# The prologue of a gated attention stack as one block, and its projections as one list of products

## The edit

The first seven blocks become one, the class Prologue. Its loads are issued in the order x first half, identity, x second half, context in two chunks, three weights, mask columns, and then biases and gates, each with its own semaphore. The layer norm is computed for four tiles at a time and applied on ScalarE; two tiles share a PSUM bank for their transposes. The low halves of weights and context are subtracted on GpSimd. The mask is handled as 128 x 16 columns, with its maximum found through a transpose and a small matmul on TensorE, and its row form is a transpose of those columns. The mask's broadcast load of 128 x 2048 is gone. Queries, keys and values form one list of products (Projections) over eight PSUM banks. The same list replaces the three projection blocks at the two later places. The scales of the raw weights on VectorE come at the ninth group of the list.

The functions that it replaces are shown above; of their removed lines only those of the callers are repeated.

```diff
+class TransposedJob:
+
+
+    def __init__(self, w, x, out, n_out, n_tok, bias, order, scratch, factor=1.0, ready=None):
+        self.w, self.x, self.out, self.bias, self.factor = w, x, out, bias, factor
+        self.order, self.scratch, self.ready = order, scratch, ready
+        self.per_entry = n_tok // B
+        self.n_out = n_out
+        self.groups = [(c, h) for c in range(n_out) for h in range(n_tok // BANK)]
+        self.on_scalar = True
+        self.transfers = n_out * B * len(order)
+
+    def part(self, i, part):
+        c, h = self.groups[i]
+        return self.out[part][:, c, h * BANK:(h + 1) * BANK]
+
+    def multiply(self, pe, bank, i):
+        c, h = self.groups[i]
+        w, x = self.w, self.x
+        if self.ready is not None:
+            self.ready(pe, c, h)
+        for k in range(KC):
+            ins = three_terms(pe, bank, w[0][:, k, c * P:(c + 1) * P], w[1][:, k, c * P:(c + 1) * P],
+                              x[0][:, k, h * BANK:(h + 1) * BANK], x[1][:, k, h * BANK:(h + 1) * BANK],
+                              k == 0, k == KC - 1)
+        return ins
+
+    def high(self, act, bank, i):
...
+class Projections:
+
+
+
+    def __init__(self, m, jobs, first_bank=0):
+        self.m, self.first_bank = m, first_bank
+        self.jobs = jobs
+        self.groups = [(job, i) for job in jobs for i in range(len(job.groups))]
+        self.highs = []
+        for job, _ in self.groups:
+            self.highs.append((self.highs[-1] if self.highs else 0) + job.on_scalar)
+
+    def bank(self, g):
+        return self.m.psum[:, (g + self.first_bank) % 8, :]
+
+    def multiply(self, pe, wait_bank=None):
+        m = self.m
+        for g, (job, i) in enumerate(self.groups):
+            if g >= 8:
+
+                pe.wait_ge(m.low_done.sem, m.low_done.at(g - 7))
+            elif wait_bank is not None:
+                wait_bank(pe, (g + self.first_bank) % 8)
+            job.multiply(pe, self.bank(g), i).then_inc(m.products.sem, 1)
+
+    def high(self, act):
+        m = self.m
+        for g, (job, i) in enumerate(self.groups):
+            if job.on_scalar:
+                act.wait_ge(m.products.sem, m.products.at(g + 1))
+                job.high(act, self.bank(g), i).then_inc(m.high_done.sem, 1)
+
+    def low(self, dve, between=None):
+        m = self.m
+        for g, (job, i) in enumerate(self.groups):
+            if between is not None:
+                between(dve, g)
+            if job.on_scalar:
+                dve.wait_ge(m.high_done.sem, m.high_done.at(self.highs[g]))
+            else:
+                dve.wait_ge(m.products.sem, m.products.at(g + 1))
+            job.low(dve, self.bank(g), i).then_inc(m.low_done.sem, 1)
+
+    def store(self, sp):
+        for g, (job, i) in enumerate(self.groups):
+            job.store(self.m, sp, i, g + 1)
+
+    def transfers(self):
+        return 16 * sum(job.transfers for job in self.jobs)
+
+    def close(self):
+        m = self.m
+        m.products.close(len(self.groups))
+        m.low_done.close(len(self.groups))
+        m.high_done.close(self.highs[-1])
+        m.stored.close(self.transfers())
+
+
+def project(m, jobs, on_pool, on_sync=None):
+
+    run = Projections(m, jobs)
     with m.block() as block:
         @block.sync
         def _(sp):
+            run.store(sp)
+
+            sp.wait_ge(m.stored.sem, m.stored.at(run.transfers()))
+            if on_sync is not None:
+                on_sync(sp)
+
+        @block.gpsimd
+        def _(pool):
+            on_pool(pool)
 
         @block.tensor
         def _(pe):
+            run.multiply(pe)
 
         @block.scalar
         def _(act):
+            run.high(act)
 
         @block.vector
         def _(dve):
+            run.low(dve)
+
+    run.close()
+
+
...
+    def queries_ready(self, pe, c, h):
+        m = self.m
+        if c == 0:
+
+            pe.wait_ge(m.x_low.sem, m.x_low.at(2 * h + 2))
+        if c == 0 and h == 0:
+            pe.wait_ge(m.piece_low.sem, m.piece_low.at(1))
+
+    def context_ready(self, pe, c, h):
+        m = self.m
+        if c == 0 and h == 0:
+
+            pe.wait_ge(m.piece_low.sem, m.piece_low.at(3 + len(self.pieces)))
+
+    def load(self, sp, x_source, ident_source, ctx_source, weights, mask_source, others):
+        m = self.m
+        half = TT // 2
+        sp.dma_start(self.res[:, 0:half, :], x_source[:, 0:half, :]).then_inc(m.x_loaded[0].sem, 16)
+        sp.dma_start(self.ident, ident_source).then_inc(m.x_loaded[0].sem, 16)
+        sp.dma_start(self.res[:, half:TT, :], x_source[:, half:TT, :]).then_inc(m.x_loaded[1].sem, 16)
+        for k in range(KC):
+            sp.dma_start(self.ctx_f32[:, k, :], ctx_source[:, k, :]).then_inc(m.staged_ctx[k].sem, 16)
+        for i in range(3):
+            sp.dma_start(self.w_f32[i], weights[i]).then_inc(m.weight_loaded[i].sem, 16)
+        sp.dma_start(self.mask_cols, mask_source).then_inc(m.ctx_loaded.sem, 16)
+        for dst, source in others:
+            sp.dma_start(dst, source).then_inc(m.early.sem, 16)
+
+    def on_tensor(self, pe):
+        m = self.m
+        pe.wait_ge(m.x_loaded[0].sem, m.x_loaded[0].at(32))
+        for p in range(TT // 2):
+
+            pe.wait_ge(m.act_ready.sem, m.act_ready.at(p + 1))
+            for c in range(KC):
+                for t in range(2):
+                    ins = pe.transpose(m.psum[:, p, (2 * c + t) * P:(2 * c + t + 1) * P],
+                                       self.z[:, 2 * p + t, c * P:(c + 1) * P], self.ident)
+            ins.then_inc(m.turned.sem, 1)
+        top_t, top_of, row_t = self.mask_views()
+
+        pe.wait_ge(m.maxima.sem, m.maxima.at(1))
+        pe.transpose(top_t, self.small["part_top"], self.ident).then_inc(m.row_made.sem, 1)
+
+        pe.wait_ge(m.maxed.sem, m.maxed.at(1))
+        pe.wait_ge(m.initial.sem, m.initial.at(1))
+        pe.matmul(top_of, self.small["ones"], self.small["diagonal"], start=True, stop=True)\
+          .then_inc(m.row_made.sem, 1)
+
+        pe.wait_ge(m.negated.sem, m.negated.at(1))
+        pe.transpose(row_t, self.small["coarse_16"].rearrange("p b t -> p (b t)"), self.ident16)\
+          .then_inc(m.row_made.sem, 1)
+
+        def wait_bank(pe, bank):
+            if bank == 7:
+
+                pe.wait_ge(m.finished.sem, m.finished.at(1))
+
+        self.run.multiply(pe, wait_bank)
+
...
+        self.split_order = [("w", 0), ("c", 0), ("c", 1), ("c", 2), ("c", 3), ("w", 1), ("w", 2)]
+        deviation(0)
+        normalise(0)
+        normalise(1)
+        deviation(1)
+        normalise(2)
+        normalise(3)
+        queries_high(0)
+        queries_high(1)
+        weight_high(0)
+        context_high(0)
+        queries_high(2)
+        queries_high(3)
+        context_high(1)
+        context_high(2)
+        context_high(3)
+        weight_high(1)
+        weight_high(2)
+
+        act.wait_ge(m.early.sem, m.early.at(16 * self.others))
+        self.run.high(act)
+        act.activation(self.tanh_g, self.tanh_g, ACT.Tanh)
+
+    def on_pool(self, pool):
+        m = self.m
+        pool.wait_ge(m.x_loaded[0].sem, m.x_loaded[0].at(32))
+        m.pchain.step(pool, pool.memset(self.small["ones"], 1.0))
+        m.pchain.step(pool, pool.tensor_tensor(self.fold, self.ident[:, 0:64], self.ident[:, 64:P], ALU.add))
+        pool.tensor_copy(self.ident16, self.ident).then_inc(m.initial.sem, 1)
+        order = [("w", 0), ("c", 0), ("c", 1), ("c", 2), ("c", 3), ("w", 1), ("w", 2)]
+        for n, (kind, i) in enumerate(order):
+
+            pool.wait_ge(m.piece_high.sem, m.piece_high.at(n + 1))
+            if kind == "w":
+                ins = pool.tensor_tensor(self.w_split[i][1], self.w_f32[i], self.w_split[i][0], ALU.subtract)
+            else:
+                k, h = self.pieces[i]
+                cols = slice(h * ASIDE, (h + 1) * ASIDE)
+                ins = pool.tensor_tensor(self.c_t[1][:, k, cols], self.ctx_f32[:, k, cols],
+                                         self.c_t[0][:, k, cols], ALU.subtract)
+            ins.then_inc(m.piece_low.sem, 1)
+
+        pool.wait_ge(m.piece_low.sem, m.piece_low.at(len(order)))
+        pool.memset(self.values[:, :, :, HEAD_W:], 1.0).then_inc(m.rows_set.sem, 1)
...
+        measure(0)
+        measure(1)
+        centre(0)
+        centre(1)
+        mask_first()
+        queries_low(0)
+        queries_low(1)
+        mask_second()
+        queries_low(2)
+        mask_third()
+        queries_low(3)
+        mask_fourth()
+
+        def between(dve, g):
+            if g == 0:
+
+                dve.wait_ge(m.early.sem, m.early.at(16 * self.others))
+            if g == 8:
+                self.raw_scales(dve)
+
+        self.run.low(dve, between)
+
+    def build(self, loads, mask_store, raw_loads):
+        m = self.m
+        self.others = len(loads[-1])
+        with m.block() as block:
+            @block.sync
+            def _(sp):
+                self.load(sp, *loads)
```

(126 more changed lines are left out.)

244 lines of the change are left out of this document (149 added, 95 removed).

## The program it belongs to

```python
x = x + tanh(g_xattn[0]) * _L0_xattn_ref(_layernorm(x), ctx_1024, mask, ...)
x = x + tanh(g_ffn[0])   * _L0_ffn_ref(_layernorm(x), ...)
x = x + tanh(g_xattn[1]) * _L1_xattn_ref(_layernorm(x), ctx_1024, ...)
x = x + tanh(g_ffn[1])   * _L1_ffn_ref(_layernorm(x), ...)

# inside _L0_xattn_ref: cross attention to the context, then self attention, 16 heads of 16
def _mha(x, ctx, mask, qw, qb, kw, kb, vw, vb):
    q = _split_heads(x @ qw + qb)
    k = _split_heads(ctx @ kw + kb)
    v = _split_heads(ctx @ vw + vb)
    scores = jnp.einsum('bqhd,bkhd->bhqk', q, k) / np.sqrt(D // H)
    scores = scores + mask
    probs = jax.nn.softmax(scores, axis=-1)
    return jnp.einsum('bhqk,bkhd->bqhd', probs, v)
# inside _L1_xattn_ref: 8 heads of 64, q = x @ Wq, k = context @ Wk, v = context @ Wv, no mask
```

## Where the time went without the edit

| what | before |
|---|---|
| time, median of 3 runs | 1313.87 us |
| time of the profiled execution | 1310.78 us |
| its span in the profile | 1309.1 us |
| PE busy | 1079.2 us (82%) |
| DVE busy | 865.4 us (66%) |
| ACT busy | 618.1 us (47%) |
| POOL busy | 472.9 us (36%) |
| projections of the first cross attention | 39.2 to 82.0 us |
| copies out of the self attention's projections | 343.2 to 370.4 us |

### Profiler output for the unedited kernel

How to read it: one execution, slowest core, us unless ns; L and a number is a source line. 1 busy time by engine, 2 the same in 40 slices (tenths; PEclk the granted TensorE clock), 3 DMA queues, 4 the chain that set the end, 5 groups by cost and what they waited for, 6 DMA issues and landing times. The chain is left out here.

```text
span 1309.1 us, 24373 instructions
## 1 busy us (share of the span) xinstructions
PE 1079.2 (82%) x8430; PEld 616.9 (47%) x8430; DVE 865.4 (66%) x1639; ACT 618.1 (47%) x946; POOL 472.9 (36%) x424
## 2 busy tenths in 40 slices
PE   1558999997669998792647898999968999999995
PEld 0231333333223334371435346777754666666663
DVE  5758888874567774777544448999977455644442
ACT  3204777785206566433433348888832234433221
POOL 0048999400059000102443006888102133334342
PEclk9966999998669999896877999999997999999998
DMA  6243111100251110000000333555100144422222
GB/s 225 93 125 112 44 53 44 43 34 1 69 149 38 40 44 9 1 1 1 1 1 1 113 113 123 161 158 168 39 33 9 37 105 108 108 41 42 41 41 57
DMA packets 55872, 85.81 MB, mean 66 GB/s; under 512 B 10112, under 2 KB 37760, under 8 KB 55376
## 3 DMA queue, kind: packets, MB, share of 16 engines
q1 hardware_dynamic: 43280, 55.41, 13.5%
q0 software_dynamic: 12496, 29.10, 9.6%
HBM read 56.44 MB, written 22.71 MB: 60 GB/s over the span
## 5 line engine op out<-in xcount | busy, mean ns | idle before, releaser
L1137 DVE TENSOR_REDUCE part_max<-psum 128x1 f32<-128x512 f32 x256 | 165.2, 686 | 16.0 <-PE psum L1006 13.3
L1111 ACT ACTIVATE probs<-psum,mask_bias 128x1024 f32<-128x1024 f32 x128 | 141.8, 1114 | 45.6 <-PE psum L1015 43.6
L1006 PE MATMUL psum<-k_buf,q_buf 49*128 49x512 f16 x256 | 103.0, 420 | 21.4 <-DMA k_buf<-mask_scr 10.0
L2255 POOL DMA_INDIRECT sums_dram<-weighted_rows,rows_of x39 | 61.8, 1586 | 155.6 <-DVE weighted_rows L2466 150.7
L772 DVE TENSOR_REDUCE neg_max<-psum 128x1 f32<-128x512 f32 x128 | 84.1, 688 | 27.0 <-PE psum L654 23.6
L1015 PE MATMUL psum<-q_buf,k_buf 50*128 50x512 f16 x256 | 97.4, 394 | 1.3 <-ACT probs L1111 1.2
L2391 ACT ACTIVATE hidden_hi<-psum 128x640 f16<-128x640 f32 x47 | 33.1, 704 | 120.4 <-PE psum L2309 120.4
L2453 DVE TENSOR_TENSOR prod<-psum,silu 128x682 f32<-128x682 f32 x47 | 40.8, 869 | 69.1 <-ACT silu L2409 66.0
L186 PE MATMUL psum<-experts,slot_x_hi 128*128 x234 | 83.1, 355 | 2.7 <-issue 2.5
L1408 ACT ACTIVATE xt_hi<-psum 128x512 f16<-128x512 f32 x128 | 70.3, 595 | 29.1 <-PE psum L1370 28.9
L1038 PE MATMUL psum<-probs,v_buf 128*32 128x256 f32 x1024 | 82.5, 395 | 1.0 <-ACT probs L1111 0.6
(11 more groups left out here) (437 smaller groups left out, 2967.4 us busy)
## 6 DMA issues: line engine op xcount, KB each, us to landing
z<-in_moe POOLq DMA_DIRECT2D x18, 512.0 KB, 4.0
z<-in_moe SPq DMA_DIRECT2D x9, 512.0 KB, 3.5
k_scr<-k_t_hi SPq DMA_DIRECT2D x16, 256.0 KB
v_buf<-values SPq DMA_DIRECT2D x16, 256.0 KB, 2.4
k_buf<-k_scr SPq DMA_DIRECT2D x32, 128.0 KB, 3.0
k_scr<-k_t_lo SPq DMA_DIRECT2D x12, 256.0 KB
k_buf<-k_scr SPq DMA_DIRECT2D x32, 96.0 KB
z<-in_moe POOLq DMA_DIRECT2D x6, 468.0 KB, 3.7
```

What stands on the lines that cost most here:

```text
L1006: pe.matmul(candidate_bank(h), q_buf[rows, r % bufs, t * P:(t + 1) * P], k_buf[rows, r % bufs, c * BANK:(c + 1) * BANK], start=True, stop= ...
L1111: act.activation(probs[:, u % 4, :, :], score_banks(u), ACT.Exp, bias=bias, scale=scale).then_inc(m.probs.sem, 1)
L1137: dve.tensor_reduce(part_max[:, r % 2, h, t, c:c + 1], candidate_bank(h), AX.X, ALU.max).then_inc(m.maxed.sem, 1)
```

## Measured

The edit saved 2.9% of the run time.

The changed kernel takes 1274.82 us (median of 4 runs, 1272.05 to 1279.34) against 1314.48 us for the kernel before, run beside it (4 runs, 1308.70 to 1318.82). The ratio is 0.971 with a 95% interval of 0.967 to 0.975, so it is faster by 2.5 to 3.3%; the medians lie 39.7 us apart. The profiled execution took 1272.05 us, with a span of 1270.3 us.

What follows compares the result with a forecast made beforehand. The prediction took the first 92 us to be bound by order, not by an engine. Prologue 26 us plus later places 7 and 5 gave 38 us, from 1313.9 to 1276 us, range 1264 to 1292.

Steps and rivals of the forecast that it cites:

- bound by its order and not by an engine: First 92 us of the kernel before: mask, weights and context prepared first; TensorE starts at 39.24 us after 14.21 us without work.
- near 21: Prologue after the change: first query products start near 21 us, after ScalarE normalises until about 16.
- near 56: Prologue after the change: the values end near 56 us instead of about 82.0, 26 us gained.
- GpSimd's low halves end near 32 us: Prologue: four context pieces at 2.3 us and three weights at 1.15 take 12.7 us on GpSimd, ending near 32.
- The step that treated them as what opens the way to the keys: Prologue: after GpSimd's low halves, 8 key and 16 value groups follow without a gap, about 25 us of work.
- the two gaps between blocks: Prologue: TensorE's two gaps between projection blocks go, 10.5 of the 26 us gained.
- the scales of the raw weights on VectorE hold nothing longer: Prologue's list of products: these scales on VectorE hold TensorE's key and value work no longer than before.
- The term for the later places: At the two later projection places the same gaps between blocks go: 7.1 us and 5.4 us.
- The sum: Whole kernel: 26 + 7 + 5 = 38 us gained, from 1313.9 to 1276 us.
- The rival: First stretch of attention: granted clock 0.50 some 40 us longer returns the gain, about 1314 us; within 1% had chance 0.04.

## Afterwards

### Why the prediction was right

The forecast was 1276 us; 1274.8 was measured. The main cause of the gain is that meetings of all engines are gone, and with them TensorE's idle time at block starts. With only the three lists of products put into the kernel before it took 0.982 of its time (interval 0.976 to 0.988); with only the later places put back in blocks the changed kernel took 0.983 of it. The rest, 1.1%, is the prologue's new front, and most of that is its single block: with the old order of loads, the low halves on VectorE and the mask by rows all at once, the kernel still took 1275.5 us. Loads in order of need, the low halves on GpSimd and the mask by columns are worth nothing that the times show; in the traces the three together move the start of attention by 6.6 us at most. That the layer norm is done four tiles at a time was never undone by itself. With the other three undone the first product started 20.2 us earlier than in the kernel before, and up to 3.2 of these may be the norm's.

Point by point:

- That the prologue is bound by its order and not by an engine was right. TensorE's 14.21 us without work before the first product are gone; x had landed at 5.8 and 8.4 us in its two halves, where 6 to 8 was estimated, that product starts at 20.55 us, where "near 21" was said, and the values end at 56.4, where "near 56" was said. 26 us were forecast for this part and 25.4 are in the trace. There is luck in this: in two more traces with the same prologue, whose query products ran at half the pace for the first 4.6 and 6.0 us behind their wait, attention started 4.4 and 4.0 us later, so a term of 21 to 25 us would have been the fair one.
- That GpSimd's low halves end near 32 us was a little pessimistic (28.8): they took 11.8 us instead of 12.7 and began at 17.0. The step that treated them as what opens the way to the keys was sound as a bound, but hid that VectorE could do the same work: with them there the attention started at 64.7 us instead of 66.2.
- That the two gaps between blocks, 10.5 us, go whole, and that the scales of the raw weights on VectorE hold nothing longer, was wrong in a small way: TensorE now waits 3.9 us for a PSUM bank behind them, and so it does with the lists alone in the kernel before. The values still ended at 56.4 us, since the first key product came at 29.24 us instead of 32 and keys and values took 23.3 us of work instead of 25.
- The term for the later places, 7 and 5 us, was sized too small. It was taken from TensorE's waits at block starts alone. From before to after the two stages became 10.7 and 4.3 us shorter, with the lists alone 10.2 and 5.7, and put back in three blocks each they grew by 10.1 and 7.6. The second figure leans on how fast the queries ran in each trace. A gap costs its own length and then slower products behind it: key products took 461 ns on average behind a gap of 3.5 us and 379 without. In a kernel with one such boundary put back, that boundary alone cost 5.8 us, of which 4.6 were the gap and the remaining 1.2 almost all slower products.
- The sum came out nearly exact since a term that the forecast didn't have took the surplus back. Between the self attention and the wide projections, where nothing was changed, the kernel took 358.1 us instead of 354.5. Over nine traces of different kernels that stretch, the same code in all, took 354.5 to 364.3 us, so 3.6 us can't be told from chance, and that the sum met the median within 1.2 us is luck. In the same place of the code the windows view of the kernel before shows granted clocks of 0.84 and 0.78, and the kernel after 0.50 and 0.63:

```profile
530.00:540.00 10.00, 5.61 (x37) 3.24 (x36) 8.67 (x28) 4.79 (x16) 0.00 (x0) 0.84 0.00 0
540.00:550.00 10.00, 8.79 (x34) 3.75 (x35) 5.57 (x9) 4.94 (x7) 4.51 (x1) 0.78 0.00 1
```

```profile
494.00:504.00 10.00, 7.21 (x35) 4.48 (x36) 7.81 (x25) 3.96 (x14) 0.00 (x0) 0.50 0.00 0
504.00:514.00 10.00, 8.73 (x28) 3.36 (x29) 4.25 (x8) 3.77 (x6) 4.50 (x1) 0.63 0.00 0
```

- The rival, that the first stretch of attention would stay at the lower clock for some 40 us longer and give the whole gain back, did not come. The kernel after has a granted clock of 0.50 from 65 to 92 us, the kernel before from 92 to 112 and 0.54 up to 122, so about as long: from the first score product to the first product with the probabilities are 26.2 us before (91.6 to 117.8) and 26.3 after (66.2 to 92.5). Its price did not come out of the row either: 40 us at half clock with TensorE 81% busy hold 32 us of products, so at most some 16 us would be lost (an estimate from that row), not 38.

```profile
65.00:75.00 10.00, 7.05 (x13) 1.22 (x13) 8.57 (x14) 0.00 (x0) 8.35 (x11) 0.50 0.79 223
75.00:85.00 10.00, 8.44 (x17) 1.51 (x16) 9.08 (x16) 0.27 (x1) 6.64 (x7) 0.50 0.63 159
...
92.00:102.00 10.00, 9.62 (x83) 2.67 (x82) 7.80 (x13) 7.24 (x8) 9.51 (x7) 0.85 0.13 47
```

What stays open: how much of the new front is owed to the regrouped layer norm is not shown. Whether the 5 to 6 us of a boundary in this kernel would be the same with less code behind each block was not tried, nor whether fewer blocks elsewhere, between norm and projections for one, would give as much.

### What to carry to other kernels

Where a kernel is a row of blocks in which all engines meet, count the boundaries first: here each one between two runs of products cost TensorE 2.7 to 6.8 us of idle time, and at the places read its products were slower behind it (461 ns instead of 379 for keys). Merging such blocks into one list over the PSUM banks needs no faster operation and no other engine for any work. When a change bundles several ideas, undo them one by one and then all together: three of these, the order of loads, the work moved to GpSimd and the mask by columns, did nothing that the times show (1275.5 us without all three, 1274.8 with them), and the bundle would have taught the wrong lesson.

### What the runs showed of the hardware

Two kernels, one with the later places in blocks again and one with a single boundary put back before the self attention's values, have the changed kernel's prologue word for word, yet their attention started 4 us later. The timelines show why. In the kernel after, the query products resumed at 25.35 us, behind the wait of 2.06 us, 0.22 us apart. In the kernel with the later blocks they resumed at 25.46, behind the same wait, 0.43 us apart, and went on so until 31.4:

```profile
25.46 0.61 PE L189 MATMUL psum<-xt_hi,cq_w_hi 128*128 128x512 f16 x1 [2.06 <-DVE xt_lo L797]
25.86 0.64 PE L190 MATMUL psum<-xt_lo,cq_w_hi 128*128 128x512 f16 x1
...
30.98 0.59 PE L190 MATMUL psum<-xt_lo,cq_w_hi 128*128 128x512 f16 x1
31.41 0.38 PE L191 MATMUL psum<-xt_hi,cq_w_lo 128*128 128x512 f16 x1
```

512 columns in 0.43 us are 1.2 GHz and in 0.215 us 2.4 GHz, both with a granted clock of 1.00 in the windows view (25 to 30 us). So the granted clock of these early stretches can't be taken for the clock of the products; their distance shows it. The Trainium skill, page "TensorE: Matmul & The Clock Gate", section "Wait — 56ns, not 53.3ns?", gives 426.7 and 215.7 ns from start to start for 512 columns at the two clocks, and the traces agree (0.43 and 0.215 us). The kernel with the single boundary and the one with the old order of loads, whose TensorE work in the prologue is the same, resumed 0.43 us apart behind a wait of 2.06 us too. So of four traces of that work three had the slow case and the changed kernel's alone the fast one, and 4 us of the prologue hang on it. What decides between the two is not shown.

VectorE's small mask operations beside GpSimd did not run slower in proportion; they ended when an instruction of GpSimd ended. In the kernel after, GpSimd's four subtractions of 2.1 us start at 18.12 us. The operation of 128x16 that started at 19.20 ended at 20.29, the next at 22.37 and the third at 24.56, about one subtraction apart, while the subtraction out of PSUM (128x512, 0.69 us) and the one with one operand in PSUM (0.16 us) took their usual time. In the kernel with old loads, low halves on VectorE and mask by rows one cast of 128x16 took 3.55 us, from 32.09 us on, beside a memset of GpSimd of 3.51 us that began at 32.10. The Trainium skill, page "SBUF — State Buffer", section "Who interferes with whom", says that VectorE and GpSimd share a pair of ports which one of them holds for a whole instruction, and that a VectorE operation with at most one input in SBUF and outside its two-port modes is free of it. By that rule the trace agrees where an operand came out of PSUM (0.69 and 0.16 us), and for the third operation, which reads two inputs in SBUF (2.16 us against 0.29 with GpSimd idle). The two casts read one input, so the rule covers them, with 1.09 and 2.05 us against 0.17 and 0.17, only if they ran in a two-port mode, which no row shows.
